# Building the near-edge one-hots of a graph pass on VectorE instead of ScalarE

**Profile.** How to read it: one execution, slowest core, us unless ns; L and a number is a source line. 1 busy time by engine, 2 the same in 40 slices (tenths; PEclk the granted TensorE clock), 3 DMA queues, 4 the chain that set the end, 5 groups by cost and what they waited for, 6 DMA issues and landing times. The chain is left out here.

```text
span 5243.9 us, 66189 instructions
## 1 busy us (share of the span) xinstructions
PE 3770.0 (72%) x14909; PEld 2350.3 (45%) x14914; DVE 2412.8 (46%) x8058; ACT 2333.0 (44%) x6527; POOL 3744.6 (71%) x3942
## 2 busy tenths in 40 slices
PE   5412777777775599467777777688788886688877
PEld 2301333333334444233433443466566665466655
DVE  6331566666653333132222223577777777322222
ACT  0301777777764211010000000455555555888886
POOL 3675777777777777667777777677777773577776
PEclk8755777777777799767777777788998887899999
DMA  2111333333330144354333333344334442433333
GB/s 60 55 46 37 106 106 106 106 106 106 106 98 7 35 156 147 94 161 122 111 112 112 111 111 111 92 109 108 107 108 108 109 108 69 123 114 114 114 114 102
DMA packets 277666, 527.87 MB, mean 101 GB/s; under 512 B 80566, under 2 KB 175259, under 8 KB 277049
## 3 DMA queue, kind: packets, MB, share of 16 engines
q0 software_dynamic: 176144, 422.24, 28.7%
q1 hardware_dynamic: 85200, 86.14, 5.0%
q10 hardware_dynamic: 15960, 15.41, 0.9%
HBM read 433.63 MB, written 89.82 MB: 100 GB/s over the span
## 5 line engine op out<-in xcount | busy, mean ns | idle before, releaser
L675 POOL DMA_INDIRECT got_attend_src_dst<-dram_gtab,gather_src x832 | 805.1, 968 | 272.6 <-issue 199.2
L577 POOL DMA_INDIRECT dram_rec_src<-rec_src x784 | 765.1, 976 | 287.4 <-issue 241.0
L1592 POOL DMA_INDIRECT got_rgcn<-dram_xtab,gather_of_type x831 | 789.2, 950 | 253.4 <-issue 159.6
L1773 POOL DMA_INDIRECT got_edge_mlp_src_dst<-dram_ptab,gather_src x832 | 786.6, 945 | 255.3 <-issue 212.9
L1695 PE MATMUL psS_rgcn<-got_rgcn,hot_rgcn 128*128 128x257 f32 x1662 | 759.6, 559 | 231.6 <-DMA got_rgcn<-dram_xtab,gather_of_type 194.4
L1899 PE MATMUL psS_edge_mlp_src_dst<-msg_edge_mlp_src_dst,hot_edge_mlp_src_dst 128*128 128x256 f32 x1664 | 674.4, 523 | 243.9 <-DVE sage_sums L1796 154.3
L1592 POOL DMA_INDIRECT got_gcn<-dram_htab,gather_rest x586 | 557.4, 951 | 178.4 <-PE psS_gcn L1695 98.1
L861 PE MATMUL psS_attend_src_dst<-msg_attend_src_dst,hot_attend_src_dst 128*128 128x264 f32 x1664 | 609.2, 452 | 89.9 <-DVE msg_attend_src_dst L747 79.7
L1695 PEld LDWEIGHTS psS_rgcn<-got_rgcn,hot_rgcn 128*128 128x128 f32 x1662 | 349.3, 255 | 604.9 <-issue 386.8
L1899 PEld LDWEIGHTS psS_edge_mlp_src_dst<-msg_edge_mlp_src_dst,hot_edge_mlp_src_dst 128*128 128x128 f32 x1664 | 353.2, 248 | 391.3 <-ACT msg_edge_mlp_src_dst L1863 322.5
L1815 DVE TENSOR_TENSOR pre_edge_mlp_src_dst<-got_edge_mlp_src_dst,psE_edge_mlp_src_dst 128x256 f32<-128x256 f32 x832 | 348.7, 419 | 281.1 <-DMA got_edge_mlp_src_dst<-dram_ptab,gather_src 274.0
(11 more groups left out here) (398 smaller groups left out, 5766.8 us busy)
## 6 DMA issues: line engine op xcount, KB each, us to landing
dram_xtab<-out_tab SPq DMA_DIRECT2D x48, 1024.0 KB
got_edge_mlp_src_dst<-dram_ptab,gather_src POOLq DMA_INDIRECT x832, 2.7
got_attend_src_dst<-dram_gtab,gather_src POOLq DMA_INDIRECT x832, 2.8
got_rgcn<-dram_xtab,gather_of_type POOLq DMA_INDIRECT x831, 2.8
dram_rec_src<-rec_src POOLq DMA_INDIRECT x784, 2.1
got_gcn<-dram_htab,gather_rest POOLq DMA_INDIRECT x586, 2.8
dram_gtab<-sums ACTq DMA_DIRECT2D x48, 132.0 KB
x_sb<-x_in SPq DMA_DIRECT2D x1, 6144.0 KB
```

The lines of the kernel that those rows point to most:

```text
L577: nc.gpsimd.indirect_dma_start(edges.to, bass.IndirectOffsetOnAxis(edges.rec[:, column, PLACE:PLACE + 1].bitcast(I32), 0), edges.rec[:, co ...
L675: nc.gpsimd.indirect_dma_start(got[:, t % U, 0:w], None, table, bass.IndirectOffsetOnAxis(row_of[:, t:t + 1], 0)).then_inc(row_in[t % U], 16)
L1592: nc.gpsimd.indirect_dma_start(got[:, t % U, 0:D], None, table, bass.IndirectOffsetOnAxis(row_of[:, t:t + 1], 0)).then_inc(row_in[t % U], 16)
L1773: nc.gpsimd.indirect_dma_start(got[:, t % U, 0:width], None, table, bass.IndirectOffsetOnAxis(row_of[:, t:t + 1], 0)).then_inc(row_in[t % ...
```

**Starting point.**

| | before |
|---|---|
| median of 3 runs | 5246.17 us (5245.6 to 5248.64) |
| profiled execution, its own time | 5245.6 us |
| its span | 5243.9 us |
| granted TensorE clock, mean | 0.803 |
| busy over the span: PE, PEld, DVE, ACT, POOL | 72%, 45%, 46%, 44%, 71% |
| first gather of the last pass, last one | 4491.0 us, 5225.6 us |
| last pass, 4800 to 4900 us: PE, DVE, ACT, POOL busy | 81.31, 25.64, 84.78, 75.94 us |
| same stretch: granted clock, DMA share | 0.95, 0.39 |

**Task.**

```python
def _L3_gnn_ref(x, edge_index, W, b):
    row, col = edge_index[0], edge_index[1]          # src, dst
    deg = jax.ops.segment_sum(ones, row, num_segments=N)
    w = dinv_sqrt[row] * dinv_sqrt[col]
    h = jax.ops.segment_sum(w[:, None] * x[col], row, num_segments=N)
    h = h @ W + b
    return jnp.where(h >= 0, h, LEAKY_ALPHA * h)
...
h = jnp.maximum(_layernorm(x, axis=-1), 0.0)
x = x + _L3_gnn_ref(h, edge_index, L3_gnn_W, L3_gnn_b)
```

**Change tried.** The near one-hots are made by VectorE, each in a single comparison (`is_equal`) of a ramp with a column, two instructions a tile instead of three; they go into two tensors, `hot_to` and `hot_of`, instead of one, and the intermediate `apart` and its semaphore go. VectorE makes bucket 0's near one-hots before its first other one-hot, and those of bucket b + 1 at steps 2 to 7 of bucket b. ScalarE keeps only the copies of `times`, which gets two buffers, and the work behind.

```diff
-            hot_near, apart = sb("hot_near", [P, 2, NEAR, P + DEEP * P], BF16), sb("apart", [P, 2, P + DEEP * P], BF16)
-            near_gaps = sem("near_gaps")
-            times, rows = sb("times", [P, DEEP, P]), sb("rows", [P, DEEP, D])
+            hot_to, hot_of = sb("hot_to", [P, 2, NEAR, P], BF16), sb("hot_of", [P, 2, NEAR, DEEP * P], BF16)
+            times, rows = sb("times", [P, 2, DEEP, P]), sb("rows", [P, DEEP, D])
...
+            def near_hot(b, i):
+
+                if near is None or b >= NB or not 0 <= i < layn.counts[b]:
+                    return
+                t = first_near[b] + i
+                wait_count(dve, near_sums, b - 1)
+                nc.vector.tensor_scalar(hot_to[:, b % 2, i, :], c.iota[:, :], to[:, t:t + 1], None, ALU.is_equal)
+                nc.vector.tensor_scalar(hot_of[:, b % 2, i, :], wide[:, :], of[:, t:t + 1], None, ALU.is_equal).then_inc(near_hots, 1)
+
             after.vector_start(dve)
+            if near is not None:
+                dve.wait_ge(widened, 1)
+                for i in range(NEAR):
+                    near_hot(0, i)
             for t in range(HOT_LEAD):
                 one_hot(t)
             for t, (b, k) in enumerate(where):
                 one_hot(t + HOT_LEAD)
+                near_hot(b + 1, k - 2)
...
-                wait_count(act, near_made, b)
+                wait_count(act, near_made, b - 1)
                 for h, (a, z) in enumerate(((0, 4), (4, DEEP))):
-                    last = nc.scalar.copy(times[:, a:z, :].rearrange("p a q -> p (a q)"), psA[b % 2][h][:, 0:(z - a) * P])
+                    last = nc.scalar.copy(times[:, b % 2, a:z, :].rearrange("p a q -> p (a q)"), psA[b % 2][h][:, 0:(z - a) * P])
                 last.then_inc(times_made, 1)
 
-            def near_gap(b, i):
...
-                wait_count(act, near_hots, t - 1)
-                nc.scalar.activation(apart[:, t % 2, 0:P], c.iota[:, :], ACT.Abs, bias=to[:, t:t + 1], scale=-1.0)
-                nc.scalar.activation(apart[:, t % 2, P:], wide[:, :], ACT.Abs, bias=of[:, t:t + 1], scale=-1.0).then_inc(near_gaps, 1)
-
-            def near_hot(b, i):
...
-                wait_count(act, near_sums, b - 1)
-                act.wait_ge(near_gaps, t + 1)
-                nc.scalar.activation(hot_near[:, b % 2, i, :], apart[:, t % 2, :], ACT.Relu, bias=c.ones[:, 0:1],
-                                     scale=-1.0).then_inc(near_hots, 1)
-
-            if near is not None:
-                act.wait_ge(widened, 1)
-                for i in range(NEAR + 1):
-                    near_gap(0, i)
-                    near_hot(0, i - 1)
             for t, (b, k) in enumerate(where):
-                near_gap(b + 1, k - 2)
-                near_hot(b + 1, k - 3)
...
-                        last = nc.tensor.matmul(psA[b % 2][a // 4][:, a % 4 * P:(a % 4 + 1) * P], hot_near[:, b % 2, i, P + a * P:P + (a + 1) * P], hot_near[:, b % 2, i, 0:P],
+                        last = nc.tensor.matmul(psA[b % 2][a // 4][:, a % 4 * P:(a % 4 + 1) * P], hot_of[:, b % 2, i, a * P:(a + 1) * P], hot_to[:, b % 2, i, :],
...
-                    last = nc.tensor.matmul(psS[b % 2][:, 0:D], times[:, a, :], rows[:, a, :], start=False, stop=False, skip_group_check=True)
+                    last = nc.tensor.matmul(psS[b % 2][:, 0:D], times[:, b % 2, a, :], rows[:, a, :], start=False, stop=False, skip_group_check=True)
```

More of the change, by code:

```diff
@@ L1623, in times_of @@
                 act.wait_ge(near_sums, b + 1)
-                wait_count(act, near_made, b)
+                wait_count(act, near_made, b - 1)
                 for h, (a, z) in enumerate(((0, 4), (4, DEEP))):
-                    last = nc.scalar.copy(times[:, a:z, :].rearrange("p a q -> p (a q)"), psA[b % 2][h][:, 0:(z - a) * P])
+                    last = nc.scalar.copy(times[:, b % 2, a:z, :].rearrange("p a q -> p (a q)"), psA[b % 2][h][:, 0:(z - a) * P])
                 last.then_inc(times_made, 1)
-            def near_gap(b, i):
-                if near is None or b >= NB or not 0 <= i < layn.counts[b]:
-                    return
-                t = first_near[b] + i
-                wait_count(act, near_hots, t - 1)
-                nc.scalar.activation(apart[:, t % 2, 0:P], c.iota[:, :], ACT.Abs, bias=to[:, t:t + 1], scale=-1.0)
-                nc.scalar.activation(apart[:, t % 2, P:], wide[:, :], ACT.Abs, bias=of[:, t:t + 1], scale=-1.0).then_inc(near_gaps, 1)
-            def near_hot(b, i):
-                if near is None or b >= NB or not 0 <= i < layn.counts[b]:
-                    return
-                t = first_near[b] + i
-                wait_count(act, near_sums, b - 1)
-                act.wait_ge(near_gaps, t + 1)
-                nc.scalar.activation(hot_near[:, b % 2, i, :], apart[:, t % 2, :], ACT.Relu, bias=c.ones[:, 0:1],
-                                     scale=-1.0).then_inc(near_hots, 1)
-            if near is not None:
-                act.wait_ge(widened, 1)
-                for i in range(NEAR + 1):
-                    near_gap(0, i)
-                    near_hot(0, i - 1)
             for t, (b, k) in enumerate(where):
-                near_gap(b + 1, k - 2)
-                near_hot(b + 1, k - 3)
                 if near is not None and k == 3:
```

**Forecast.** GpSimd's gathers were taken to bound the last pass, 733 of its 740 us. Nothing gained from relieving ScalarE and 18 us lost to gathers beside wide compares took 5247 us to 5264 us, range 5246 to 5300 us.

**Effect.** Change in run time: +1.1%.

| | before | changed |
|---|---|---|
| median | 5247.41 us (5245.6 to 5248.65, 4 runs) | 5306.25 us (5305.24 to 5307.98, 4 runs) |
| ratio | | 1.0114, 95% interval 1.01 to 1.0129 |
| span of the profile shown | 5243.9 us | 5300.1 us |
| first and last gather of the last pass | 4491.0, 5225.6 us | 4487.4, 5281.8 us |
| from the first to the last | 734.6 us | 794.4 us |

The change made the kernel slower by 58.8 us, 1.1%. Its last pass alone, from the first gather to the last, is longer by 59.8 us; the stages ahead of it ended 3.6 us earlier than in the profile of the kernel before.

A forecast was written before the change was run, and what follows sets the result against it.

The forecast's parts named there:

- GpSimd sets the pace, and its waits on TensorE are not real ones.: Last gather pass: 586 gathers at 1.25 us are 733 of 740 us; the 0.30 us gaps aren't waits for TensorE.
- The 12.6 of 15 us per bucket taken off ScalarE give back nothing.: Last pass: Relus and Abs leaving ScalarE, about 12.6 of 15 us per bucket, save no time, being off GpSimd's path.
- VectorE has room, at 25% and 32% more: Last pass: 12 compares more per bucket put VectorE at 25% + 32% busy, still with room.
- The wide compare costs about 0.5 us.: Last pass, VectorE: a 640-wide compare takes about 0.5 us, estimated from a 784-wide cast of 0.57 us.
- What each costs GpSimd: 17% of its time, together 25 us, taken as 18 us.: Last pass: 294 wide compares, 147 us, slow the gathers by 17% of that, 25 us, lowered to 18 us.
- The rival, wide compares that hold GpSimd as little as the short ones and a time of 5247 us,: Last pass: gathers stay at 0.95 us beside wide compares, time stays 5247 us; chance of within 0.2%: 0.36.

**Why the prediction had the direction and the cause, and a third of the size.**

**The main cause.** The change is slower by 58.8 us since VectorE's 640-wide compares, in the plain form of 0.54 us that is called double-rate here, hold up GpSimd's gathers, and GpSimd sets the pace of the last pass. The 586 gathers of the pass took 557.4 us before and 617.1 us after, with the idle time between them at 178.4 us in both. With an accumulator output added, a form called single-rate here in which the same compares take 0.87 us, the gathers took 557.7 us and the kernel 5245.72 us, against 5246.39 us for the kernel before, though VectorE then worked longer. With each cut into five short ones the kernel took 5254.12 us, and with the wide ones back on ScalarE 5252.05 us. The forecast was 5264 us, 18 us of loss where 58.8 us were measured.

- *GpSimd sets the pace, and its waits on TensorE are not real ones.* Right. The profile puts 98.1 us of GpSimd's idle time before down to TensorE, but each piece is 0.30 us, the same as with nothing to wait for, and the sum of idle time is 178.4 us in all five profiles of this pass that are shown. A wait that is always as long as the shortest one isn't a wait.
- *The 12.6 of 15 us per bucket taken off ScalarE give back nothing.* Right that nothing comes back: ScalarE went from 84.78 to 9.67 us busy in 100 us, and with the single-rate form of the compare, which keeps it that idle, the time is that of before within about 0.1%. The amount was 11.1 us per bucket (624.8 us busy from 4480 us on before, 79.4 us after, 49 buckets); the 12.6 us adds up the durations of instructions that overlap.
- *VectorE has room, at 25% and 32% more.* Right that it has room; it is 46% busy in the stretch and not 57%, as an instruction starts before the one ahead of it ends (0.46 us after the start of a wide compare that takes 0.54 us). Even at 253.9 us for the wide compares instead of 158.9 us nothing was late.
- *The wide compare costs about 0.5 us.* Right: 0.54 us.
- *What each costs GpSimd: 17% of its time, together 25 us, taken as 18 us.* This step failed. It was 59.7 us of gathers' time for 158.9 us of wide compares, 38%. The 17% was read from two 784-wide operations in an earlier stage, which lay beside two DMA issues that had got 0.14 and 0.05 us longer:

```profile
286.21 1.10 POOL L577 DMA_INDIRECT dram_rec_src<-rec_src  x1 [0.30 <-issue]
286.62 0.57 DVE L400 TENSOR_SCALAR key_i_dst<-dst_i_dst 128x784 int32<-128x784 int32 x1
287.22 0.57 DVE L401 CAST key_dst<-key_i_dst 128x784 bf16<-128x784 int32 x1
287.61 1.01 POOL L577 DMA_INDIRECT dram_rec_src<-rec_src  x1 [0.31 <-issue]
...
305.78 3.00 POOL L577 DMA_INDIRECT dram_rec_src<-rec_src  x1 [0.30 <-issue]
306.00 0.87 DVE L408 COPY rec_dst<-src_i_dst 128x784 int32<-128x784 int32 x1
306.71 1.96 DVE L412 CAST rec_dst<-third_dst 128x2352 bf16<-128x2352 f32 x1
```

  That is a sample of two, and where in a gather an operation falls decides what it costs. The sum then went further the wrong way, down for operations "somewhat shorter". The last three rows point to another measure: the issue of 3.00 us ended at 308.78 us, 0.11 us after the cast (308.67 us), as an issue would that waits for the end of that operation. In the changed kernel 148 of 586 gathers started while a wide compare ran, with 0.35 us left of it on average, and they took 0.39 us more each on average, together 57.8 us. Two things made it that much. More gathers than by chance started inside a compare, and earlier in it: a compare runs for 158.9 of the pass's 794.4 us, so by chance (an estimate) some 117 gathers would start in one, with 0.27 us left, 32 us in all, which is still well short of what was measured. And 103 of the 148 met a second compare before they ended; these took 0.44 us more, against 0.29 us for the 43 that met only one.
- *The range of 5246 to 5300 us* was too tight on the slow side for that reason: its upper end allowed 54 us, less than the 57 us that three gathers in each of 49 buckets cost at the 0.39 us measured here.
- *The rival, wide compares that hold GpSimd as little as the short ones and a time of 5247 us,* didn't come true for this form of the compare. It is what the single-rate form gives: gathers at 557.7 us, the kernel at 5245.72 us.

The Trainium skill, on the page "SBUF — State Buffer", section "Who interferes with whom", states that VectorE and GpSimd share a pair of SBUF ports as an exclusive lock, that an instruction of VectorE takes it in its two-port modes, and that GpSimd is then starved of port time for generating the descriptors of its DMAs. The trace agrees: a gather that started in a double-rate compare took 1.336 us instead of 0.946 us, and one that started in a single-rate compare 0.945 us. The same section excepts the form of `tensor_scalar` that also writes out its accumulator; the trace agrees, 0.87 us instead of 0.54 us for the compare and no gather held. It also says that whoever issues first has the ports for the whole instruction, and that the other is blocked. The trace agrees in that short compares beside a gather went from 0.27 to 0.42 us, and differs in that a gather doesn't shut VectorE out from its start to its end: five wide compares that started 0.18 us after a gather ran in 0.54 us, and those gathers took no longer than 0.946 us. That the blocking comes by the ports is the page's account; the runs show that it goes with the form and the length of the instruction.

**What to carry to other kernels.**

Where GpSimd issues gathers back to back and sets the pace, a long double-rate compare on VectorE is paid twice, in its own time and in that of the gathers. What it costs them goes by the gathers that start while one runs and by what is left of it then, not by a share of VectorE's time. Here that product, 148 times 0.35 us, is 51 us of the 59.7 us; a second compare that meets the same gather adds to it, and a count by chance gave only 32 us, so leave the range wide on the slow side. If such work has to go to VectorE, cut it into short instructions (128 wide here: the gathers lost 6.6 us instead of 59.7 us) or give it a single-rate form, which here cost VectorE 0.33 us a piece and the gathers nothing. Freeing an engine is worth what the pacing engine waits for it, and before reading a wait as one, compare it with the gap that is there when nothing is waited for.

**What the runs showed of the hardware that was not expected.**

- An accumulator output that nobody reads turned a compare of 640 elements from 0.54 us into 0.87 us, and thereby made the kernel 1.1% faster than with the quicker compare.
- A gather isn't held by every compare that overlaps it. Where a single wide compare started 0.18 us after the gather, 5 gathers took no longer at all (mean 2 ns less than 0.946 us). Where it started 0.64 to 0.65 us after, one of the two waited: in 5 cases the gather took 0.43 us longer and the compare its 0.54 us, in 4 the gather took 0.95 us and the compare 0.62 us.

```profile
4751.24 0.95 POOL L1591 DMA_INDIRECT got_gcn<-dram_htab,gather_rest  x1 [0.30 <-PE psS_gcn L1682]
4751.88 0.63 DVE L1610 TENSOR_SCALAR hot_of_gcn<-wide_gcn,near_dst 128x640 bf16<-128x640 f32 x1
...
4816.06 1.38 POOL L1591 DMA_INDIRECT got_gcn<-dram_htab,gather_rest  x1 [0.31 <-PE psS_gcn L1682]
4816.71 0.54 DVE L1610 TENSOR_SCALAR hot_of_gcn<-wide_gcn,near_dst 128x640 bf16<-128x640 f32 x1
```

  So there are moments within a gather at which the two engines meet, and others at which they don't. These are few gathers, no run placed the compares on purpose, and where exactly the moments lie stays open.
- Five 128-wide compares in a row let a gather in between them: 564.0 us of gathers for 1465 short compares in the double-rate form, against 617.1 us for 293 wide ones.
